# Context bytes as 16-bit words with a zero high byte in the matmul, and x's bytes transposed in pairs

### Which function is being tuned?

```python
def fake_quant(x, scale, zp):
    q = jnp.clip(jnp.round(x / scale + zp), 0.0, 255.0)
    return (q - zp) * scale

def xattn(x1, x2):                      # x1: layernorm of x, x2: the context
    return jnp.matmul(fake_quant(x1, s1, z1), fake_quant(x2, s2, z2))

def ffn(v):                             # v: 2048 rows of 2048
    hits = jax.nn.softmax(v @ centroids.T / 0.1, axis=-1) > 0.01
    query_sel, cluster_sel = jnp.any(hits, axis=1), jnp.any(hits, axis=0)
    dense = v @ weight.T + bias
    return jnp.where(query_sel[:, None] & cluster_sel[assignments][None, :], dense, 0)

x = x + xattn(layernorm(x), ctx_4096)
x = x + ffn(layernorm(x))
```

### Which lines change?

The quantized context byte is written straight into the low byte of a 16-bit word whose high byte was set to zero once, and that word is the fp16 operand of the matmul; read as fp16 it is the byte times 2^-24, so the product's scale gets a factor of 2^24. The zero point of the context is no longer taken off ahead of the matmul. What is missing is a constant for each row of x, the sum of its quantized row times the zero point: `query_sums` forms these sums for both batches with 256 matmuls of one moving column between the two batches, and `mean_column` adds the constant to the mean that is saved for the rebuilding of the residual. The centring uses the mean of what is there, so the constant drops out of it.

The bytes of x are written so that two bytes of one 16-bit word hold the columns m and m + 1024. TensorE transposes these words, 8 blocks for a row tile in place of 16, and ScalarE reads every second byte out of PSUM, takes the zero point off and writes fp16. Four PSUM banks of the transposes are used one by one. The passes `to_f16` and `dequant_ctx` are gone.

```diff
         ctx_f = [RC[:, h, :].bitcast(F32).rearrange("p (k n) -> p k n", k=KH) for h in range(2)]
-        cu = [cu8[:, h, :].rearrange("p (k n) -> p k n", k=KH) for h in range(2)]
 
         q2_a = RQ[:, :].bitcast(F16).rearrange("p (s k n) -> p s k n", s=2, k=NK)
         q2_b = RX[:, 2 * D * 2:].bitcast(F16).rearrange("p (s k n) -> p s k n", s=2, k=NK)
         q2 = [q2_a[:, 0], q2_a[:, 1], q2_b[:, 0], q2_b[:, 1]]
+
+        q2_low = [b.rearrange("p (s k n e) -> p s k n e", s=2, k=NK, e=2)[:, s, :, :, 0]
+                  for b in (RQ[:, :], RX[:, 2 * D * 2:]) for s in range(2)]
         q1T1 = R0[:, :].bitcast(F16).rearrange("p (k m) -> p k m", k=NK)
         mean_std = RX[:, :].bitcast(F32).rearrange("p (s m) -> p s m", s=2)
...
                 return q1T1[:, k, :]
-            n, h = NT // 2 + k // 2, k % 2
+            n, h = NT // 2 + k % KH, k // KH
             return XYh[:, n, 2 * MB + h * MB:2 * MB + (h + 1) * MB]
 
...
 
-        ps_t = [[ps[4 + 2 * s + h][:, :].bitcast(F16).rearrange("p (k m) -> p k m", m=P) for h in range(2)] for s in range(2)]
+        ps_t = [ps[4 + s][:, :].bitcast(F16).rearrange("p (k m) -> p k m", m=P) for s in range(4)]
+        ps_u = [ps[4 + s][:, :].bitcast(U8).rearrange("p (k m e) -> p k m e", m=P, e=2) for s in range(4)]
 
         (x_in0, x_in1, c_in0, c_in1, par_in, xt_in0, xt_in1, misc_in, asg_in, cent_in, w_in0, w_in1, stats_in, stats_saved,
...
             load_xT(1, 0, 0)
+
+            sp.wait_ge(sums_ready, 2)
 
             def feed1(n, p):
...
             pool.memset(ident[:, :], 0.0).then_inc(consts, 1)
+            pool.memset(RQ[:, 0:4 * D].bitcast(F32), 0.0).then_inc(low_zero, 1)
+            pool.memset(RX[:, 4 * D:].bitcast(F32), 0.0).then_inc(low_zero, 1)
             pool.wait_ge(consts, 1)
             pool.affine_select(out=ident[:, :], in_=ident[:, :], compare_op=ALU.not_equal, fill=1.0,
...
-                pool.wait_ge(mu_ready, GB * (b + 1))
-                pool.dma_start(stats_dram[0:1, b * MB:(b + 1) * MB], MR[0:1, :]).then_inc(stats_saved, 16)
+                pool.wait_ge(true_ready, b + 1)
+                pool.dma_start(stats_dram[0, b * MB:(b + 1) * MB].rearrange("(t p) -> p t", p=P), true_mean[:, :],
+                               allow_slow_non_contiguous=True).then_inc(stats_saved, 16)
 
             def save_std(b):
...
 
-            def to_f16(t, s):
-
-                wait(act, u8_ready, t + 1)
-                wait(act, tp_ready, 2 * t - 2)
-                apart(act, t)
-                act.activation(xqs[s], xu[s], ACT.Identity, bias=col(NZI1)).then_inc(xq_ready, 1)
-
-            def place_q1T(b, t, m, s):
-
-                for h in range(2):
-                    wait(act, tp_ready, 2 * t + h + 1)
-                    apart(act, m)
+            def place_q1T(b, t, m, bank):
+
+                wait(act, tp_ready, t + 1)
+                apart(act, m)
+                for e in range(2):
                     if b == 0:
-                        dst = XYh[:, NT // 2 + 4 * h:NT // 2 + 4 * h + 4, 2 * MB:4 * MB].rearrange(
-                            "p n (h m) -> p n h m", h=2)[:, :, :, bass.ts(m, P)]
-                        src = ps_t[s][h].rearrange("p (n h) m -> p n h m", h=2)
+                        dst = XYh[:, NT // 2:NT, (2 + e) * MB:(3 + e) * MB][:, :, bass.ts(m, P)]
                     else:
-                        dst, src = q1T1[:, 8 * h:8 * h + 8, bass.ts(m, P)], ps_t[s][h]
-                    act.activation(dst, src, ACT.Copy).then_inc(q1_ready, 1)
-
-            def dequant_ctx(T, slot, free):
-
-                for h in range(2):
-                    wait(act, cu8_ready[h], T + 1)
-                    if h == 0:
-                        wait(act, attn_ready, free)
-                    act.activation(q2[slot][:, KH * h:KH * (h + 1), :], cu[h], ACT.Identity, bias=col(NZI2)).then_inc(q2_ready, 1)
-
-            def quant_ctx(T, halves=(0, 1)):
+                        dst = q1T1[:, KH * e:KH * (e + 1), bass.ts(m, P)]
+                    act.activation(dst, ps_u[bank][:, :, :, e], ACT.Identity, bias=col(NZI1)).then_inc(q1_ready, 1)
+
+            def quant_ctx(T, slot, free, halves=(1,)):
 
                 for h in halves:
                     act.wait_ge(c_in[h], 16 * (T + 1))
-                    wait(act, q2_ready, 2 * T - 1 + h)
-                    act.activation(cu[h], ctx_f[h], ACT.Identity, scale=col(INV_S2), bias=par[:, 3:4]).then_inc(cu8_ready[h], 1)
+                    if h == halves[0]:
+                        wait(act, attn_ready, free)
+                    act.activation(q2_low[slot][:, KH * h:KH * (h + 1), :], ctx_f[h], ACT.Identity,
+                                   scale=col(INV_S2), bias=par[:, 3:4]).then_inc(q2_ready[h], 1)
 
             def square(b, j, s):
...
             link(dve.tensor_tensor(col(S12), par[:, 0:1], par[:, 2:3], ALU.mult))
+            link(dve.tensor_scalar(col(S12T), col(S12), 2.0 ** 24, None, ALU.mult))
+            link(dve.scalar_tensor_tensor(out=col(NZS), in0=col(S12), scalar=-1.0, in1=par[:, 3:4], op0=ALU.mult, op1=ALU.mult))
+            link(dve.scalar_tensor_tensor(out=col(NZSD), in0=col(NZS), scalar=float(D), in1=col(D1), op0=ALU.mult, op1=ALU.mult))
 
             link(dve.tensor_scalar(cst[:, SCRATCH:SCRATCH + 2], frac, 0.0, None, ALU.not_equal))
...
                 dve.wait_ge(inv_ready, t + tiles)
-                wait(dve, xq_ready, t - 1)
-                dve.tensor_scalar(xu[s].rearrange("p (h m) -> p h m", h=2), xs(t), vst[:, 6, s:s + 1], vst[:, 8, s:s + 1],
+                wait(dve, tp_ready, t - 1)
+                dve.tensor_scalar(xu[s].rearrange("p (m e) -> p e m", e=2), xs(t), vst[:, 6, s:s + 1], vst[:, 8, s:s + 1],
                                   ALU.mult, ALU.add).then_inc(u8_ready, 1)
 
-            def quant_ctx(T, halves=(0,)):
+            def quant_ctx(T, slot, free, halves=(0,)):
 
                 for h in halves:
                     dve.wait_ge(c_in[h], 16 * (T + 1))
-                    wait(dve, q2_ready, 2 * T - 1 + h)
-                    dve.tensor_scalar(cu[h], ctx_f[h], col(INV_S2), par[:, 3:4], ALU.mult, ALU.add).then_inc(cu8_ready[h], 1)
+                    if h == halves[0]:
+                        wait(dve, attn_ready, free)
+                    dve.tensor_scalar(q2_low[slot][:, KH * h:KH * (h + 1), :], ctx_f[h], col(INV_S2), par[:, 3:4],
+                                      ALU.mult, ALU.add).then_inc(q2_ready[h], 1)
 
             def add_group(b, n, g, bank, p):
...
                 yv = XY[:, n, b * MB + g * G:b * MB + (g + 1) * G]
-                dve.scalar_tensor_tensor(out=yv, in0=ps[bank][:, :], scalar=col(S12), in1=yv,
+                dve.scalar_tensor_tensor(out=yv, in0=ps[bank][:, :], scalar=col(S12T), in1=yv,
                                          op0=ALU.mult, op1=ALU.add).then_inc(y_ready, 1)
 
             def add_attention(b, n, p):
                 for g in range(GB):
                     add_group(b, n, g, 2 * p + g, p)
+
+            def sum_shift():
+
+                dve.wait_ge(sums_ready, 2)
+                dve.tensor_scalar(shift[:, :, :].rearrange("p b t -> p (b t)"), ps[6][:, 0:2 * MT], col(NZS), col(NZSD),
+                                  ALU.mult, ALU.add).then_inc(shift_step, 1)
+
+            def mean_column(b, bank, c):
+
+                dve.wait_ge(mcol_ready, b + 1)
+                if b == 0:
+                    dve.wait_ge(shift_step, 1)
+                wait(dve, stats_saved, 32 * b)
+                dve.tensor_tensor(true_mean[:, :], ps[bank][:, c:c + MT], shift[:, b, :], ALU.add).then_inc(true_ready, 1)
 
             def add_sum(b, n):
...
         def _(pe):
-            def transposes(t, s):
-                pe.wait_ge(xq_ready, t + 1)
-                for h in range(2):
-                    wait(pe, q1_ready, 2 * t - 3 + h)
-                    for k in range(8):
-                        last = pe.transpose(ps_t[s][h][:, k, :], xqs[s][:, (8 * h + k) * P:(8 * h + k + 1) * P], ident[:, :])
-                    last.then_inc(tp_ready, 1)
+            def transposes(t, s, bank):
+
+                pe.wait_ge(u8_ready, t + 1)
+                wait(pe, q1_ready, 2 * t - (6 if isinstance(t, int) and t < MT else 2))
+                for k in range(KH):
+                    last = pe.transpose(ps_t[bank][:, k, :], xu_pairs[s][:, k, :], ident[:, :])
+                last.then_inc(tp_ready, 1)
 
             def group(b, n, g, slot, bank, frac):
                 acc, qt = ps[bank][:, :], q2[slot]
                 if frac:
 
                     for k in range(NK):
-                        qm = q1T(b, k)[:, g * G:(g + 1) * G]
                         for c in range(3):
-                            one = dparts[:, 0, c:c + 1].to_broadcast([P, G])
-                            two = dparts[:, 1, c:c + 1].to_broadcast([P, P])
-                            pe.matmul(acc, qt[:, k, :], one, start=(k == 0 and c == 0), stop=False)
```

(95 more changed lines are left out.)

### What does the profiler show before the change?

The page is one execution under the profiler, slowest core; times in us unless marked ns, Lnnn a source line. Parts: engine busy times, 40 slices in busy tenths (PEclk is TensorE's granted clock), DMA queues, the critical chain, the costliest instruction groups (busy, mean ns, idle before and its releaser), DMA issues.

```text
span 1061.7 us, 13921 instructions
## 1 busy us (share of the span) xinstructions
PE 960.8 (90%) x5060; PEld 454.3 (43%) x5060; DVE 640.9 (60%) x941; ACT 340.3 (32%) x332; POOL 183.2 (17%) x102
## 2 busy tenths in 40 slices
PE   1689999698896758979999999999999999999998
PEld 1344444244344325634444444444444444444443
DVE  7786662795996599868755354345354353443433
ACT  4767675776752153422201101101011011011000
POOL 0014232663332376700000000000000000000000
PEclk9799999898998888989999999999999999999999
DMA  8867864555531100102301201112021021010000
GB/s 300 316 218 271 292 230 160 177 181 177 180 137 41 33 7 1 53 38 74 115 30 60 69 30 59 42 47 69 20 69 59 30 69 59 30 59 30 20 30 30
DMA packets 32499, 103.80 MB, mean 98 GB/s; under 512 B 5584, under 2 KB 5584, under 8 KB 30288
## 3 DMA queue, kind: packets, MB, share of 16 engines
q1 hardware_dynamic: 32336, 103.32, 28.0%
q0 software_dynamic: 128, 0.02, 0.1%
HBM read 86.53 MB, written 16.79 MB: 97 GB/s over the span
## 4 chain that ended last, share of the span: by engine, by line
PE 70%; DVE 12%; issue 9%; POOL 4%; ACT 4%; DVEq 1%; DMA 1%; POOLq 0%; ACTq 0%; SPq 0%
PE ps L1319 19%; PE ps L1320 19%; PE ps L1321 19%; PE ps L1180 12%; DVE XY L842 4%; POOL acc L412 4%; DVE RX L837 2%; DVE XY L796 2%; DVE XY L778 1%; DVE bnst L730 1%; PE ps L1163 1%; ACT XY L481 1%; PE ps L1206 1%; ACT RX L508 1%; DVE RX L806 1%
## 5 line engine op out<-in xcount | busy, mean ns | idle before, releaser
L1319 PE MATMUL ps<-XY,R 128*128 128x512 f16 x1024 | 391.3, 382 | 18.6 <-DVE R L969 16.4
L1320 PE MATMUL ps<-XY,R 128*128 128x512 f16 x1024 | 391.2, 382 | 0.0
L1321 PE MATMUL ps<-XY,R 128*128 128x512 f16 x1024 | 390.9, 382 | 0.0
L673 ACT ACTIVATE acc<-ps,rsel,osc 128x512 f32<-128x512 f32 x63 | 48.6, 777 | 472.7 <-PE ps L1321 438.6
L1114 DVE TENSOR_TENSOR acc<-acc,RQ 128x512 f32<-128x512 f32 x63 | 43.4, 689 | 242.4 <-ACT acc L673 242.4
L1319 PEld LDWEIGHTS ps<-XY,R 128*128 128x128 f16 x1024 | 101.0, 99 | 140.3 <-issue 13.0
L1321 PEld LDWEIGHTS ps<-XY,R 128*128 128x128 f16 x1024 | 100.9, 98 | 122.8 <-issue 3.5
L1320 PEld LDWEIGHTS ps<-XY,R 128*128 128x128 f16 x1024 | 100.7, 98 | 119.7 <-issue 3.2
L1180 PE MATMUL ps<-R,RQ 128*128 128x512 f16 x512 | 116.9, 388 | 20.9 <-ACT RQ L489 12.7
L368 POOL PARTITION_ALL_REDUCE wst<-wst x16 | 8.5, 533 | 505.0 <-DVE wst L965 469.3
L1180 PEld LDWEIGHTS ps<-R,RQ 128*128 128x128 f16 x512 | 50.2, 100 | 87.7 <-DVE XY L778 19.0
(11 more groups left out here) (155 smaller groups left out, 897.9 us busy)
## 6 DMA issues: line engine op xcount, KB each, us to landing
RC<-in_ctx_t SPq DMA_DIRECT2D x64, 512.0 KB, 4.3
XY<-in_x SPq DMA_DIRECT2D x16, 1024.0 KB, 7.7
XY<-in_xT SPq DMA_DIRECT2D x32, 512.0 KB, 5.3
out_t<-RQ SPq DMA_DIRECT2D x64, 256.0 KB, 2.1
RC<-in_w_t SPq DMA_DIRECT2D x8, 1024.0 KB, 5.0
R<-in_w_t SPq DMA_DIRECT2D x8, 1024.0 KB, 6.1
RX<-row_stats SPq DMA_DIRECT2D x1, 2048.0 KB, 7.1
RX<-in_cent_t SPq DMA_DIRECT2D x1, 512.0 KB, 4.3
```

The lines of the kernel that those rows point to most:

```text
L673: act.activation(t_out[g % 2], ps[banks[s][g]][:, :], ACT.Identity, scale=osc[:, s, :], bias=bcol(o)).then_inc(masked_ready, 1)
L1319: pe.matmul(acc, w_hi[s][:, k, :], hi, start=(k == 0), stop=False)
L1320: pe.matmul(acc, w_hi[s][:, k, :], lo, start=False, stop=False)
L1321: return pe.matmul(acc, w_lo[s][:, k, :], hi, start=False, stop=(k == NK - 1))
```

### How long did it take before?

| | |
|---|---|
| median of three runs | 1064.71 us (1061.15 to 1066.05) |
| the profiled execution | 1063.5 us, span 1061.7 us |
| TensorE matmul busy | 960.8 us (90%) |
| VectorE busy | 640.9 us (60%) |
| ScalarE busy | 340.3 us (32%) |
| GpSimd busy | 183.2 us (17%) |
| chain that ended last, by engine | TensorE 70%, VectorE 12%, issue 9%, GpSimd 4%, ScalarE 4% |
| ScalarE L489 (context to fp16) | 64 pieces, 52.2 + 17.4 us |
| ScalarE L468 (x's bytes to fp16) | 16 pieces, 16.0 + 15.9 us |
| TensorE L1163 (transposes) | 256 matmuls, 10.1 + 10.1 us |

### Faster or slower?

New time over old: 1.008, so slower.

The changed kernel took 1072.42 us (median of seven runs, 1071.56 to 1074.38) beside 1064.51 us for the kernel before: a ratio of 1.008, interval 1.0064 to 1.0097. It is slower by about 8 us where 7.7 us less were forecast.

A forecast was written before the change was run, and what follows sets the result against it. Bounds: ScalarE at the start, TensorE to 168 us, then VectorE, GpSimd and ScalarE. Gains of 7 to 8 and 3.6 us, less added matmuls, put centring 7 us sooner; with 1 to 2 us later, 1057 us, range 1048 to 1071.

The forecast's parts named there:

- 7 to 8 us gained at the start: Before the matmuls resume at 62.5 us: 5 us of VectorE waiting and ScalarE's 2 us conversion of x's bytes go away.
- 0.45 us for each of eight tiles: Steady stretch to 168 us, bound by TensorE: half of the transposes go, 3.6 us in all; batch 0 ends near 157 us.
- one-column matmuls ahead of batch 1: 256 matmuls, each with its own weights, at about 41 ns: 10 us, up to 20 at a low clock.
- keep their lengths: After centring starts, 7 us sooner, shorter ScalarE queues give 1 to 2 us; later stages stay as long, the gain reaches the end.
- VectorE's wait of 5.01 us for a square root: At the start, the square root is queued behind conversions on ScalarE; removing these takes 5 us of waiting away.
- the forecast 20 us (157 to 177): From batch 0's end near 157 us to centring near 177: one-column matmuls, an attention group, the mean (1.88 us), narrow fp32 matmuls.
- the attention group behind them: One attention group after the one-column matmuls, ahead of centring, was to take 3.5 us.
- the sixteen narrow fp32 matmuls: The mean's matmuls ahead of centring were to take about 3 us, as line 1206 takes.
- The feared case, 38 us of exposed weight loads: One-column matmuls lower the clock and expose 0.15 us loads; centring 20 us late, about 1080 us; slower by over 0.5%: 0.18.

### Why was the prediction wrong?

The prediction said 1057 us: 7 to 8 us gained at the start, 0.45 us for each of eight tiles, 10 to 20 us spent on the one-column matmuls ahead of batch 1, and later stages that "keep their lengths", so that the gain reaches the end. Measured were 1072.42 us, in place of 1064.51 for the kernel before.

**The main cause: the saving of the mean.** The kernel came out 8 us slower for the most part because of one DMA. The step that failed worst is that later stages keep their lengths. The change also writes the mean to memory as 1024 separate elements of 4 bytes, where the kernel before wrote a row in 16 pieces of 256 bytes; the prediction gave that no time at all. With the row put back alone (which leaves the added constant out of what is saved) the kernel took 1066.26 us in place of 1072.42, so about 6 of the 8 us lost are this save. Put alone into the kernel before (where it wrote a constant in place of the mean), the scattered save made it 1079.68 us in place of about 1063. The save itself landed late, and so did the context halves issued behind it. Issue to landing (KB, us), first in the kernel before:

```profile
row_stats<-RX POOLq DMA_DIRECT2D x1, 4.0 KB, 1.9
row_stats<-true_mean POOLq DMA_DIRECT2D x1, 4.0 KB, 10.1
```

Behind it the context's transfers ran at 18 to 45 GB/s from 186 to 194 us, in windows of 2 us, where the kernel before moved 281 and 350 GB/s in the two windows from 190 to 194 us, and GpSimd's first sum of squares came 15.82 us after its copy in place of 6.97; with the row it came after 7.20 us. Who issues the elements did not matter: from ScalarE the time was 1072.36 us and the idle stretch 15.86 us. GpSimd had long been done with what it waits for; the trace has two records of a change of its code (MODIFY_POOL_CONFIG) at that point, between the copy and the sum. That this code crawls in as the context does is inferred from both being slow together, not shown.

That the same save cost 6 us here and 16 us in the kernel before can be followed from the start of centring, with which the second layernorm of batch 0 begins (us):

| | changed | changed, row put back | before, scattered save | before |
|---|---|---|---|---|
| from there to the first sum of squares | 19.2 | 10.6 | 19.3 | 10.4 |
| from there to the end of batch 0's squares | 72.3 | 67.6 | 75.2 | 65.6 |
| GpSimd idle between its copy and its first sum of squares, batch 1 | 9.41 | 7.27 | 13.87 | 7.42 |

The first sum of squares came 8.6 and 8.9 us late. At the end of batch 0's squares the changed kernel was 4.7 us late and the kernel before 9.6; in batch 1 the second save added 2.1 and 6.5 us. The sums are 6.8 and 16.1 us. Why the changed kernel made up for a part in batch 0 was not tested; its ScalarE has 91 us less to do. In batch 1 the order of two DMAs differs: the changed kernel issued a weight tile of 1 MB 0.6 us ahead of the save, and it landed in 4.8 us; the kernel before with the scattered save issued it 0.9 us behind, and it took 14.5 us.

The Trainium skill (DMA: Bandwidth & Descriptors, Rules for kernel authors) says that a non-contiguous last dimension becomes one descriptor per element and should be rearranged to be contiguous. The trace's record of the save has 8 x 128 elements of 4 bytes, and the runs agree as far as the cost goes, at 6 us for one such DMA per batch here and 16 us in the kernel before. The Trainium skill (GPSIMD Engine Reference, Instruction dispatch) says that the first call of freshly loaded code pays about 6 us. The trace shows 6.97 and 7.20 us undisturbed, and 15.82 us behind the scattered writes.

**The path from there to the end.** ScalarE does the squares and the context halves in one queue. Its next square waited 14.55 us for GpSimd, the context halves behind it were late, and TensorE stood still for 8.05 us. A lead of 2.0 us at the start of centring became a lag of 4.8 us when batch 0's squares were summed. In batch 1 GpSimd's stretch was 9.41 us in place of 7.42, and the lag grew to 7.0 us at its first sum of squares.

**The start brought nearly nothing in place of 7 to 8 us.** The matmuls resumed 1.3 us sooner (61.27 us in place of 62.54), but the next 48 took 13.34 us in place of 12.07, and both kernels were done with them at 74.61 us: the granted clock was 0.50 of full speed from 62 to 66 us, 0.57 in the kernel before, after TensorE had waited 3.78 us in place of 2.58. So the lead of 3.6 us at the end of batch 0 is that of the halved transposes alone, eight times 0.44 us. With only the row put back, which leaves the start as it is, the matmuls resumed at 62.26 us, so one profile tells this to about 1 us.

Two things held the start up. The two zero fills of the context words were put ahead of GpSimd's constants, which ScalarE's first square root waits for. Start of the changed kernel:

```profile
0.87 1.81 POOL L364 MEMSET RQ<- 128x2048 f32 x1
2.62 1.80 POOL L365 MEMSET RX<- 128x2048 f32 x1
15.69 0.28 POOL L367 TENSOR_SCALAR_AFFINE_SELECT ident<-ident 128x128 f16<-128x128 f16 x1 [11.27 <-issue]
16.60 0.20 ACT L474 ACTIVATE vst<-vst 128x2 f32<-128x2 f32 x1
18.30 1.35 DVE L746 TENSOR_SCALAR xu<-XY,vst 128x2048 uint8<-128x2048 f32 x1
...
51.61 0.17 DVE L729 RECIPROCAL vst<-vst 128x2 f32<-128x2 f32 x1 [0.40 <-ACT vst L474]
```

The same steps in the kernel before:

```profile
8.81 0.28 POOL L355 TENSOR_SCALAR_AFFINE_SELECT ident<-ident 128x128 f16<-128x128 f16 x1 [7.88 <-issue]
14.19 1.35 DVE L762 TENSOR_SCALAR xu<-XY,vst 128x2048 uint8<-128x2048 f32 x1
```

The fills set both back, the first step of the constants from 8.81 to 15.69 us and the first bytes of x by 4.1 us; with the fills moved alone the first step ran at 8.99 us. On top of the row, moving the fills back gave another 3.1 us (1066.26 to 1063.18 us). But even so the matmuls resume only 2.7 us sooner than before (59.84 us, seen with the fills moved alone). The forecast took VectorE's wait of 5.01 us for a square root to be on the path. It did vanish (0.40 us, in the last line of the changed kernel), and the bytes of the last two tiles still had to wait: their transposes stand in TensorE's queue behind four groups of matmuls, and those begin only after a branch between two versions of batch 0's code that holds TensorE's sequencer for 6.04 us in the trace (6.07 before), until 40.26 us. A wait that vanished on an engine other than the bounding one was booked as gained time.

**What held.** Halving the transposes gave 14.70 - 14.26 = 0.44 us a step, as forecast. The one-column matmuls took 9.0 us where 10 were forecast, and from the end of batch 0's matmuls at about 164.5 us to centring it was 17.4 us, not more than the forecast 20 us (157 to 177). Part of that is luck: the attention group behind them took 4.99 us where 3.5 were forecast, and the sixteen narrow fp32 matmuls 1.84 us where about 3 were. The feared case, 38 us of exposed weight loads, did not come; the clock did fall while they ran (a mean of 0.77 of full speed was granted from 164 to 174 us, so part of it at the lower level of 1.2 GHz), and the attention group took its 4.99 us in place of the 3.61 us of a group in the kernel before.

**What stays open.** With the row and the moved fills the last add of batch 0 comes 5.2 us sooner than before, centring 3.8, the end of batch 0's squares 2.0 and the end of the kernel 0.1. So most of the lead is given back between 163 and 322 us (0.8 us is left at the last add of batch 1), about 1.4 us of it ahead of centring, where the matmuls for the sums were added. The change also holds the loads of batch 1's context back until these sums are done (the first is issued at 174.70 us in the changed kernel, at 169.65 before). In the rest of the stretch VectorE is nearly always busy in either kernel (19.93 of 20 us from 220 to 240 us in both), and no run separates what takes the last 3 us.

### What carries over to other kernels?

Ask of a change what it does to memory besides the compute it moves: a DMA of 4-byte elements, four kilobytes in all, once for each batch, cost 6 us here, and the forecast had no term for it. Lay such a vector out as a row before it is written; issuing the DMA from ScalarE in place of GpSimd did not help. No run saved the whole mean, with its constant, as a row, so what the laying out costs is not shown. Look also at what is issued right behind such a DMA: what was on its way before it was not slowed. And count a vanished wait as a gain only on the engine whose queue sets the next common point; look there for what else is ahead in the same queue, as the branch and the four groups were here.

### What did the runs show of the hardware?

A DMA of 1024 writes of 4 bytes took 10.1 us to land; the same 4 KB in 16 pieces of 256 bytes took 1.9 us in the kernel before and 2.5 with the row put back. The transfers that were issued behind the scattered one hardly moved until it had landed: 26 GB/s from 188 to 192 us in the changed kernel, 215 GB/s with the row. The context halves, issued 4.5 and 5.6 us behind it, took 9.6 and 9.8 us to land, 3.3 and 4.2 us in the kernel before. GpSimd's start after a change of code lengthened with it, from 7 to nearly 16 us.

Transfers that were issued ahead of such a DMA, or together with it, were not slowed in these runs. Both kernels save the standard deviation in the same scattered form, and in the kernel before this save, issued at 256.32 us, took 12.4 us to land. But the transfers beside it were issued between 2 us ahead of it and 0.3 us behind it, and from 256 to 260 us they ran at 269 to 293 GB/s.

A matmul of one moving column with a new 128 x 128 weight tile took 35 ns on average (256 in 9.0 us, gaps included), though the granted clock fell in that stretch (0.77 on average from 164 to 174 us).
